# Expert FFN with routed tokens: pads in 16 runs, last ranks moved ahead, deeper rings, and the down product one pair behind

### What does this kernel compute?

```
x = x + tanh(g_xattn) * cross_attention(layernorm(x), ctx)   # one memory row per token, picked by argmax, then 16 heads
x = x + tanh(g_ffn) * ffn(layernorm(x))

def ffn(x):                                  # 8*256 tokens of 128, 32 experts, hidden size 128
    scores = softmax(x @ router_w.T + router_bias)
    topk_scores, topk_idx = top_k(scores, 4)
    topk_scores = topk_scores / topk_scores.sum(-1)
    h = silu(einsum('nd,ehd->neh', x, gate_w)) * einsum('nd,ehd->neh', x, up_w)
    sel = take(einsum('neh,edh->ned', h, down_w), topk_idx)
    out = (sel * topk_scores).sum(1)
    return out + silu(x @ sgate_w.T) * (x @ sup_w.T) @ sdown_w.T     # shared expert
```

### What does the change do?

The pads' source becomes a tile of 16 partitions with 8 rows on each, in a part of `wide` that is free once the scores are done, so that a pad of 128 rows is written as 16 runs of 4,160 bytes. SyncE issues 20 pads and ScalarE 12 (before: 24 and 8), and the write of the dump region moves from stage 7 to just before the pads. The last group's ranks go before the first chunk of the second shared block on TensorE; on VectorE, rows and pads go before weights and that chunk, and the items before the second chunk. The ring of loaded pairs grows from 8 to 16, that of outputs from 4 to 8. The down product of a pair follows one pair behind its gate and up products instead of two, and the late chunks begin at pair 5 instead of pair 2.

```diff
-LATE = {2 + 5 * i // 2: (2 + i // 8, i % 8) for i in range(16)}
+LATE = {5 + 5 * i // 2: (2 + i // 8, i % 8) for i in range(16)}
+XRING, YRING = 16, 8
...
-        pad = sb("pad", [128, ROW])
+        pad = wide[0:16, 2048:2048 + 8 * ROW]
...
         def sp_step(sp, st):
-            if st.c == 7:
-                sp.wait_ge(table_loaded, 48)
-                sp.dma_start(xs_scr[E * CAP:E * CAP + 128], pad[:, :]).then_inc(dump_set, 16)
+            if st.c == B + 2:
+                sp.wait_ge(score_done, 8 * B)
+                sp.dma_start(pad, pad_rows).then_inc(pad_loaded, 16)
...
                 pe_shared_down(pe, 0, (2, 4))
-                pe_shared_chunk(pe, 1, 0)
                 pe_ranks(pe, Step(B + 4), 4)
-                for c in range(1, SHC):
+                for c in range(SHC):
                     pe_shared_chunk(pe, 1, c)
...
                 route_ranks(dve, 4)
-                dve_shared_chunk(dve, 1, 0)
-                route_weights(dve, 4)
                 route_rows(dve, 4)
                 route_pads(dve)
+                route_weights(dve, 4)
+                dve_shared_chunk(dve, 1, 0)
+                route_items(dve)
                 dve_shared_chunk(dve, 1, 1)
-                route_items(dve)
...
+                eng.dma_start(xs_scr[bass.ds(row, 128)].rearrange("(p r) n -> p (r n)", p=16), pad).then_inc(padded, 16)
...
         def sp_items(sp):
 
+            sp.wait_ge(pad_loaded, 16)
+            sp.dma_start(xs_scr[E * CAP:E * CAP + 128].rearrange("(p r) n -> p (r n)", p=16), pad).then_inc(dump_set, 16)
             sp.wait_ge(pad_ready, 1)
-            pads(sp, mybir.EngineType.SP, (0,))
+            pads(sp, mybir.EngineType.SP, 0, 8)
             sp.wait_ge(items_ready, 1)
...
-            pads(sp, mybir.EngineType.SP, (8, 16))
+            pads(sp, mybir.EngineType.SP, 8, 8)
+            pads(sp, mybir.EngineType.SP, 16, 4)
...
-                if q >= 8:
-                    sp.wait_ge(xs_done, q - 7)
-                    sp.wait_ge(y_copied, 2 * (q - 7))
-                    sp.wait_ge(y_scattered[q % 4], 32 * (q // 4 - 1))
+                old = q - XRING
+                if old >= 0:
+                    sp.wait_ge(xs_done, old + 1)
+                    sp.wait_ge(y_copied, 2 * (old + 1))
+                    sp.wait_ge(y_scattered[old % YRING], 32 * (old // YRING + 1))
...
         def act_y(act, q):
 
             act.wait_ge(y_done, q + 1)
-            if q >= 4:
-                act.wait_ge(y_scattered[q % 4], 32 * (q // 4))
+            if q >= YRING:
+                act.wait_ge(y_scattered[q % YRING], 32 * (q // YRING))
...
-                if q >= 2:
-                    at = (q - 2) % 4 * 2
-                    pe_down(pe, q - 2, experts[at:at + 2])
+                if q >= 1:
+                    at = (q - 1) % 4 * 2
+                    pe_down(pe, q - 1, experts[at:at + 2])
...
-                if q >= 2:
-                    act_y(act, q - 2)
+                if q >= 1:
+                    act_y(act, q - 1)
...
+                if c == 0:
+                    act_pads(act, 20, 8)
                 if c == 1:
-                    act_pads(act)
+                    act_pads(act, 28, 4)
```

More of the change, by code:

```diff
@@ L175, in build @@
         item_row = flat[0:1, 1024:1280].bitcast(U32)
-        xt = flat[:, 1280:1280 + 16 * ROW].rearrange("p (b w n) -> p b w n", b=8, w=2)
-        xt_u = flat[:, 1280:1280 + 16 * ROW].bitcast(U32).rearrange("p (b w n) -> p b w n", b=8, w=2)
-        hid_s = flat[:, 4096:6144].rearrange("p (c n) -> p c n", c=SHC)
+        xt = flat[:, 1280:1280 + 2 * XRING * ROW].rearrange("p (b w n) -> p b w n", b=XRING, w=2)
+        xt_u = flat[:, 1280:1280 + 2 * XRING * ROW].bitcast(U32).rearrange("p (b w n) -> p b w n", b=XRING, w=2)
+        hid_s = flat[:, 6144:8192].rearrange("p (c n) -> p c n", c=SHC)
         shared = wide[:, 0:2048].rearrange("p (t d) -> p t d", d=D)
@@ L182, in build @@
         counts = wide[:, 6144:6144 + 6 * (E + 1)].rearrange("p (c e) -> p c e", c=6)
-        y_sb = wide[:, 5120:6144].rearrange("p (b w n) -> p b w n", b=4, w=2)
+        pad = wide[0:16, 2048:2048 + 8 * ROW]
+        y_sb = wide[:, 4096:6144].rearrange("p (b w n) -> p b w n", b=YRING, w=2)
         w_item = flat_probs[:, 0:2048].rearrange("p (b w n) -> p b w n", b=4, w=2)
@@ L389, in pool_weights @@
             if g == 0:
-                pool.wait_ge(table_loaded, 48)
+                pool.wait_ge(table_loaded, 32)
             if g >= POW_FROM:
@@ L786, in load_ffn @@
                 act.dma_start(dest_sb[:, :], dest).then_inc(table_loaded, 16)
-                act.dma_start(pad[:, :], pad_rows).then_inc(table_loaded, 16)
             act.dma_start(gu_sb[:, es], gate_up_t[:, es]).then_inc(ffn_loaded, 16)
@@ L984, in dve_step @@
             if st.c == min(ROUTE_AT):
-                dve.wait_ge(table_loaded, 48)
+                dve.wait_ge(table_loaded, 32)
                 nc.vector.tensor_copy(tri_bf[:, :], triangle)
@@ L1021, in build @@
         pay_filled, scattered = sem("pay_filled"), [sem(f"scattered{i}") for i in range(RING)]
+        pad_loaded = sem("pad_loaded")
         routed, pad_set, pad_ready, padded, dump_set = sem("routed"), sem("pad_set"), sem("pad_ready"), sem("padded"), sem("dump_set")
@@ L1025, in build @@
         shared_added = sem("shared_added")
-        xt_loaded = [sem(f"xt_loaded{i}") for i in range(8)]
+        xt_loaded = [sem(f"xt_loaded{i}") for i in range(XRING)]
         xs_done, xs_copied = sem("xs_done"), sem("xs_copied")
@@ L1029, in build @@
         y_done, y_copied = sem("y_done"), sem("y_copied")
-        y_scattered = [sem(f"y_scattered{i}") for i in range(4)]
+        y_scattered = [sem(f"y_scattered{i}") for i in range(YRING)]
         y_loaded = [sem(f"y_loaded{i}") for i in range(NT // 2)]
@@ L1227, in item_values, with pads, act_pads @@
             return values
[L1229 to L1238, removed]
+        def pads(eng, engine, first, n):
+            _, rows = nc.values_load_multi_w_load_instructions(
+                pad_row[0:1, first:first + n], engines=[engine], min_val=0, max_val=E * CAP - 128,
+                skip_runtime_bounds_check_because="a region holds as many rows as there are tokens, and a pad")
+            for row in rows:
+                eng.dma_start(xs_scr[bass.ds(row, 128)].rearrange("(p r) n -> p (r n)", p=16), pad).then_inc(padded, 16)
+        def act_pads(act, first, n):
             act.wait_ge(pad_ready, 1)
-            pads(act, mybir.EngineType.Activation, (24,))
+            act.wait_ge(pad_loaded, 16)
+            pads(act, mybir.EngineType.Activation, first, n)
         def sp_items(sp):
+            sp.wait_ge(pad_loaded, 16)
+            sp.dma_start(xs_scr[E * CAP:E * CAP + 128].rearrange("(p r) n -> p (r n)", p=16), pad).then_inc(dump_set, 16)
             sp.wait_ge(pad_ready, 1)
-            pads(sp, mybir.EngineType.SP, (0,))
+            pads(sp, mybir.EngineType.SP, 0, 8)
             sp.wait_ge(items_ready, 1)
@@ L1259, in sp_items @@
                     rows = item_values(mybir.EngineType.SP, 2 * q, 8, 1)
-                if q >= 8:
-                    sp.wait_ge(xs_done, q - 7)
-                    sp.wait_ge(y_copied, 2 * (q - 7))
-                    sp.wait_ge(y_scattered[q % 4], 32 * (q // 4 - 1))
+                old = q - XRING
[3 more added lines that the diff above has]
+                    sp.wait_ge(y_scattered[old % YRING], 32 * (old // YRING + 1))
                 for w in range(2):
-                    sp.dma_start(xt[:, q % 8, w], xs_scr[bass.ds(rows[q % 4 * 2 + w], 128)]).then_inc(xt_loaded[q % 8], 16)
+                    sp.dma_start(xt[:, q % XRING, w], xs_scr[bass.ds(rows[q % 4 * 2 + w], 128)]).then_inc(xt_loaded[q % XRING], 16)
         def pe_xs(pe, q):
-            pe.wait_ge(xt_loaded[q % 8], 32 * (q // 8 + 1))
+            pe.wait_ge(xt_loaded[q % XRING], 32 * (q // XRING + 1))
             if q >= 2:
@@ L1272, in pe_xs @@
             for w in range(2):
-                last = nc.tensor.transpose(xs_bank[q % 2][:, 128 * w:128 * w + 128], xt[:, q % 8, w, 0:D], ident[:, :])
+                last = nc.tensor.transpose(xs_bank[q % 2][:, 128 * w:128 * w + 128], xt[:, q % XRING, w, 0:D], ident[:, :])
             last.then_inc(xs_done, 1)
@@ L1331, in act_y @@
             act.wait_ge(y_done, q + 1)
-            if q >= 4:
-                act.wait_ge(y_scattered[q % 4], 32 * (q // 4))
+            if q >= YRING:
+                act.wait_ge(y_scattered[q % YRING], 32 * (q // YRING))
             for w in range(2):
-                nc.scalar.activation(y_sb[:, q % 4, w], lg[:, q % 2, 128 * w:128 * w + 128], ACT.Copy,
-                                     scale=xt[:, q % 8, w, D + 1:D + 2]).then_inc(y_copied, 1)
+                nc.scalar.activation(y_sb[:, q % YRING, w], lg[:, q % 2, 128 * w:128 * w + 128], ACT.Copy,
+                                     scale=xt[:, q % XRING, w, D + 1:D + 2]).then_inc(y_copied, 1)
         def pool_y(pool, q):
```

(15 more changed lines are left out.)

### What does the profiler show before the change?

One profiled execution on the slowest core, in us unless ns is written; L12 is line 12 of the kernel. 1 busy time (PEld: TensorE's weight loads), 2 busy tenths in 40 slices (PEclk: granted clock), 3 DMA queues, 4 the chain that ended last, 5 costly groups with the idle time before them and its releaser, 6 DMA issues.

```text
span 514.8 us, 6787 instructions
## 1 busy us (share of the span) xinstructions
PE 383.0 (74%) x1848; PEld 211.7 (41%) x1848; DVE 292.0 (57%) x693; ACT 205.8 (40%) x489; POOL 240.3 (47%) x310
## 2 busy tenths in 40 slices
PE   0678899899998897968969966638888788687600
PEld 0233333343333332423323225327667666686600
DVE  1358788868988996688457445512343343333017
ACT  1322155545564553543525441104554455445300
POOL 1245333321342346515715677500667766766730
PEclk9977698957985888577656586867999999988755
DMA  7759365224341342330402231663233333232038
GB/s 204 218 163 269 112 185 133 61 79 88 106 86 30 100 95 61 69 61 26 95 21 63 63 82 41 104 108 81 71 86 91 89 81 82 78 85 79 13 118 290
DMA packets 44020, 51.06 MB, mean 99 GB/s; under 512 B 8966, under 2 KB 35986, under 8 KB 42704
## 3 DMA queue, kind: packets, MB, share of 16 engines
q1 hardware_dynamic: 31920, 32.26, 26.3%
q0 software_dynamic: 5632, 9.53, 6.2%
q10 hardware_dynamic: 6432, 8.86, 5.6%
HBM read 31.95 MB, written 17.47 MB: 96 GB/s over the span
## 4 chain that ended last, share of the span: by engine, by line
PE 41%; DVE 19%; DMA 19%; issue 7%; SPq 6%; POOL 3%; ACT 3%; ACTq 2%; POOLq 0%; DVEq 0%
PE ring L440 9%; DMA y_tok<-wide,stacks 5%; PE ring L450 5%; DVE row_max L864 5%; DMA att_den<-att_scr 5%; DMA stacks<-xs_scr 5%; PE ring L1299 4%; PE pv L485 4%; POOL y_tok L1342 3%; DMA att_scr<-att_raw 3%; PE lg L471 3%; DVE att_den L915 3%; SPq L1236 2%; PE lg L1325 2%; DVE top_at L848 2%
## 5 line engine op out<-in xcount | busy, mean ns | idle before, releaser
L1342 POOL DMA_INDIRECT y_tok<-wide,stacks x96 | 94.9, 989 | 64.5 <-ACT wide L1335 43.7
L864 DVE TENSOR_REDUCE row_max<-ring 128x2 f32<-128x512 f32 x128 | 84.2, 685 | 32.0 <-PE ring L450 30.6
L707 ACT ACTIVATE probs<-lg 128x512 f32<-128x512 f32 x112 | 63.2, 604 | 62.8 <-PE lg L471 61.6
L382 POOL DMA_INDIRECT xs_scr<-pay,pos_i x64 | 62.8, 981 | 27.4 <-issue 17.5
L440 PE MATMUL ring<-wide,q_t 128*128 128x400 f32 (+1 forms) x128 | 71.0, 688 | 1.9 <-ACT q_t L735 0.9
L450 PE MATMUL ring<-k_max,stacks 48*128 48x256 bf16 x256 | 56.7, 322 | 20.5 <-DVE row_max L864 19.3
L1316 DVE TENSOR_TENSOR probs<-probs,ring 128x256 f32<-128x256 f32 x48 | 20.0, 417 | 64.7 <-PE lg L1325 53.2
L1299 PE MATMUL ring<-probs 128*128 128x128 f32 x384 | 56.3, 295 | 0.4 <-DVE probs L1316 0.3
L1299 PEld LDWEIGHTS ring<-probs 128*128 128x128 f32 x384 | 52.1, 211 | 1.2 <-issue 0.7
L345 POOL DMA_INDIRECT mem<-in_ctx_rows,row_at x16 | 16.2, 1011 | 75.3 <-DVE row_at L852 75.0
L450 PEld LDWEIGHTS ring<-k_max,stacks 48*128 48x128 bf16 x256 | 21.6, 105 | 67.9 <-DVE row_max L864 41.1
(11 more groups left out here) (152 smaller groups left out, 493.8 us busy)
## 6 DMA issues: line engine op xcount, KB each, us to landing
wide<-in_ctx_t SPq DMA_DIRECT2D x8, 800.5 KB, 5.3
stacks<-xs_scr SPq DMA_DIRECT2D x96, 65.0 KB, 1.9
gu_sb<-in_gate_up_t ACTq DMA_DIRECT2D x4, 1024.0 KB, 7.9
gu_sb<-y_tok SPq DMA_DIRECT2D x8, 512.0 KB, 6.7
stacks<-stacks SPq DMA_DIRECT2D x8, 384.0 KB, 4.6
down_sb<-in_down_t ACTq DMA_DIRECT2D x4, 512.0 KB, 8.7
att_scr<-att_raw SPq DMA_DIRECT2D x32, 64.0 KB
xs_scr<-pad SPq DMA_DIRECT2D x25, 65.0 KB, 2.6
```

What stands on the lines that cost most here:

```text
L382: nc.gpsimd.indirect_dma_start(out=xs_scr, out_offset=bass.IndirectOffsetOnAxis(ap=pos_i[:, t, k:k + 1], axis=0), in_=pay[:, t % (RING * L ...
L707: nc.scalar.activation(probs[:, j, 512 * c:512 * c + 512], exp_bank(st, n), ACT.Exp, scale=DH ** -0.5).then_inc(exp_done, 1)
L864: nc.vector.tensor_reduce(row_max[:, p, t, 2 * hp:2 * hp + 2], ring[:, 2 + n % 2].rearrange("p (w m) -> p w m", w=2), AX.X, ALU.max).then_ ...
L1342: nc.gpsimd.indirect_dma_start(out=y_tok, out_offset=bass.IndirectOffsetOnAxis(ap=xt_u[:, q % 8, w, D:D + 1], axis=0), in_=y_sb[:, q % 4, ...
```

### How fast was the old version?

| | |
|---|---|
| median of 3 runs | 520.88 us (520.47 to 527.47) |
| profiled execution | 518.17 us, span 514.8 us |
| TensorE (PE) busy | 383.0 us, 74% |
| VectorE (DVE) busy | 292.0 us, 57% |
| GpSimd (POOL) busy | 240.3 us, 47% |
| ScalarE (ACT) busy | 205.8 us, 40% |
| mean granted TensorE clock | 0.798 |
| from 350 us on: output scatters (L1342) | 94.9 us of POOL in 96 instructions |

### Did it help?

Change in run time: -3.2%.

The changed kernel takes 506.55 us (median of 4 runs, 503.24 to 508.4) against 522.25 us before: ratio 0.9677, 95% interval 0.9583 to 0.977. It is faster, by about 15.7 us, and the forecast was 21.5 us. The profiled execution took 503.24 us, its span is 500.7 us against 514.8 us.

What follows compares the result with a forecast made beforehand. The prediction took the pads and then the pair loop to bound the kernel, one after the other. Gains of 7.5 + 3 + 12.5 = 23 us, less 1 or 2, gave 520.9 - 21.5 = about 499 us, range 493 to 506.

Steps and rivals of the forecast that it cites:

- the larger term: Pair loop: with rings of 16 and 8 GpSimd alone sets the pace, 122 us instead of 134.6, 12.5 us saved.
- the pads' term: Before the pair loop: rows known 3.3 us earlier, queue stalls ended for about 4 us, first load 7.5 us earlier.
- The earlier start of the loop: Loop start: down product one pair behind and late chunks from pair 5 bring first scatter 3 us closer to first load.
- TensorE could follow: Pair loop: TensorE keeps up, having been busy 8.17 us while four pairs went by in 10 us at clock 1.00.
- the rival that it waits in every pair: Pair loop: close down products keep TensorE at 1.2 GHz, 48 pairs 196 us, kernel about 570 us; chance of slower 0.02.
- the pad rows: Ahead of the pads: ranks pass a shared chunk and the weights, so rows are known some 3.3 us earlier.
- the tail: After the last output scatter, from 494.03 us on: stays as it was, no gain.
- a start at the lower clock: Deduction from the summed gain of 23 us: 1 or 2 us lost because the start runs at the lower clock.

### Why was the prediction nearly right, and which step failed?

The forecast was 499 us, 21.5 us less than before; measured were 506.55 us against 522.25, 15.7 us less. The range ended at 506: the measured time lies just above it, and the measured ratio, applied to the 520.9 us that the forecast started from, gives 504.1 us, inside it. The direction and the larger term were right; the pads' term came out on the wrong side.

**The main cause of the gain: the pair loop no longer stalls on loads that wait for scatters, and runs at the pace of GpSimd's scatters.** The forecast took 95 scatter intervals of 1.28 us, 122 us instead of 134.6. Measured were 122.6 us, so 12.0 of the 14.1 us between the two spans: GpSimd's waits inside the loop fell from 19.9 to 6.4 us. (Of the 43.7 us of waits that the prediction named, 23.8 lie ahead of the first scatter; its sum did not use them.) The test of it put the rings (8 loaded pairs, 4 outputs) and the down product's distance (two pairs, late chunks from pair 2) back together, with pads and ranks as changed: the scatters spread over 134.5 us again and the kernel took 522.67 us, as long as before (ratio 1.0025, 0.9969 to 1.0081).

**Which part of the change made it was not what the prediction implied.** It gave the 12.5 us to the rings of 16 and 8, and the down product only 3 us of an earlier start. With the rings alone put back to 8 and 4 the scatters took 123.0 us, with the down product (and the late chunks) alone put back 123.1 us. Each of the two is enough. Whether the distance or the later start of the late chunks is the second cure was not tried, nor was one ring without the other. The traces fit this account: a slot of the ring of loads is held from its load to the landing of its scatter, and in the kernel before SyncE's queue waited 68.9 us in 35 loads for such landings. GpSimd goes once around the old ring of eight pairs in 8 x 2 x 1.28 = 20.5 us, and the kernel before took 22.4 us for it on average (134.6 x 8 / 48). Either a turn shorter by a pair or more slots make it fit. The second cure on top of the first is worth nothing in the loop.

**The earlier start of the loop** was mis-sized a little: 3 us expected between the first load and the first scatter, 2.1 us measured (13.2 to 11.1). With the down product two behind again it was 14.4 us, so the distance is worth 3.3 us at these rings, as forecast. The rest goes with the clock: in the 10.6 us from the landing of the first load on it was granted at 0.82 in the kernel before and 0.74 in the kernel after. Over all kernels with the down product one behind this start took 9.9 us where the clock was 0.88 there and 11.1 where it was 0.74, and two behind 13.2 us at 0.82 and 14.4 at 0.71.

**TensorE and the clock.** The forecast held that TensorE could follow, against the rival that it waits in every pair and stays at the 1.2 GHz level (570 us). That was right: after the first two pairs the eight gate and up products took 0.89 us instead of 1.71, and the granted clock was 1.00 from 360 to 460 us.

**The step that failed: the pads.** The prediction said that fewer issues at 0.52 us each, and 16 long packets instead of 128 short ones, would end the queue's stalls and bring the first load 7.5 us forward. The pad rows were indeed known earlier, 4.6 us in the trace, of which 3.6 us lie between the last mask of chosen experts and the pad rows (5.7 us before, 2.1 after) and the rest ahead of that, where executions differ anyway. But from there to the first load it took 25.7 us instead of 20.9, and all of it was lost again: first load at 346.4 us, before 346.2. Two things were wrong in that step.

First, the new source is slow. The 16 rows lie on partitions 0 to 15. With the same long runs from partitions 0, 8, 16 to 120, the first load came 20.7 us after the pad rows, the second shared block ended 18.0 instead of 24.8 us after them, and a pad cost the DMA engines 3.7 us instead of 9.4. From pad rows to end that kernel needs 174.4 us against 180.0. The long runs are not at fault: with short ones from the same 16 neighbours the first load came 30.5 us after the pad rows, with short ones from all 128 partitions 22.6. That it counts where the 16 partitions lie was shown; the mechanism inside the chip was not. The Trainium skill, page "SBUF — State Buffer", section "Door 1: The DMA port swizzle", says that a transfer's bandwidth depends on how many of the 16 ports its partitions reach; by its formula partitions 0 to 15 reach 4 and the spread ones 8. The traces agree in direction: 101 GB/s in the stretch with neighbours, 124 GB/s spread.

Second, the stage was largely bound by the DMA engines, and the sum counted only issues, though in the kernel before the engines were already nine tenths busy from 2.3 to 14.2 us after the pad rows. With short pads from 128 partitions SyncE had issued everything 14.4 us after the pad rows, as the sum had it, and the first load still came 8.2 us later, while the engines had been at nine tenths or more. The Trainium skill, page "DMA: Bandwidth & Descriptors", section "Rules for kernel authors", says that spreading transfers over SyncE's, ScalarE's and GpSimd's queues saves only issue time, since all run on the same 16 engines; the runs fit it: with short pads as before, but 12 of them on ScalarE instead of 8 and all issued 14.4 us after the pad rows instead of 18.3, the first load came 22.6 us after them instead of 20.9. The split between the queues was not changed alone. On ScalarE they cost something else: its own work waits behind its issues (10.66 us in the kernel after, 5.47 before).

So the 4.2 us that the pads were to save after their rows are known came in none of the forms tried: the best, long runs from spread partitions, needed 20.7 us, and the kernel before 20.9. There the engines had room again, but an issue took 0.50 us instead of 0.33, and the last pad was issued only 19.1 us after the pad rows.

Against the forecast, the pad stage is 9 us longer (+4.8 instead of -4.2). The other stages came out within 0.1 us of their forecast in sum, but by errors that cancel: the pad rows 1.3 us earlier than thought, 1.1 of it from ahead of the change, the loop's start 0.9 and its pace 0.5 us short, the tail 0.2 us shorter. The 1 or 2 us that the sum took off for a start at the lower clock are far less than the one stage that it missed.

### What carries over to other kernels?

Before many transfers are made "better" by longer runs, look at what bounds the stretch: if the DMA row shows nines, count engine time per transfer (share x 16 x window / number), and keep the source of a 16-row transfer on partitions that lie apart (a pad cost 9.4 us of engine time from neighbours, 3.7 from spread ones, 7.7 as short rows from 128 partitions). A ring that stalls can be mended by a shorter turn or by more slots; test each alone, since the second of two cures may do nothing. And measure between marks inside the trace when whole executions of the same code differ by more than the effect.

### What did the runs show that was not expected?

- The source's partitions change the engine time of a transfer by a factor of 2.5 (9.4 and 3.7 us for 16 runs of 4,160 bytes), at the same engines, queues and destination.
- How long a pad holds the queue that issues it depends on its source, and not on full engines alone: up to 2.60 us on SyncE with long runs from 16 neighbours, never over 0.38 us with short runs from 128 partitions, though the engines were nine tenths busy then too. Why was not tried.
- A stage before the change moved on its own. In seven executions whose code is the same up to there but for the load of the pad's source, the pad rows were known between 319.6 and 331.8 us. Between 100 and 200 us the granted clock was 0.88 in the three with early pad rows (319.6 to 320.7 us) and 0.78 to 0.81 in the four with late ones (328.8 to 331.8 us). The rows of the kernel after and of the one with spread partitions:

```profile
100.00:200.00 100.00, 87.31 (x405) 34.91 (x404) 87.97 (x182) 51.93 (x110) 39.72 (x65) 0.88 0.35 85
```

```profile
100.00:200.00 100.00, 89.03 (x379) 35.92 (x378) 83.68 (x175) 51.51 (x110) 32.76 (x54) 0.81 0.35 81
```

  TensorE is busy about as long in both, and gets through 405 instructions in the one and 379 in the other. The first 100 us alone do not sort the executions: 0.83 both in the kernel after and in the one with rings of 8 and 4, whose pad rows were known at 330.7 us. What makes the clock differ was not tried.
